# Products that nobody reads, put on TensorE at the ends and starts of stages and inside the self attention of a transformer block

## The edit

A function `keep_busy(into, n)` issues `n` products with the stationary `ones_b` and the moving `mask_q` repeated four times (128x512 bf16), into a bank. Each starts and ends its own accumulation, nothing waits for one and nothing reads the result. It is called in five places of the code: twice at the end of T ahead of an attention (9 and 5), at the start of E (16), at the end of E ahead of an attention (6), in the attention before the second scores (6), and before the turn of the maxima (6). In this program the pair of calls in T runs twice, that in E's start three times, that in E's end twice and each of those in the attention four times: 17 groups and 136 products in all.

```diff
--- before.py
+++ after.py
@@ -1611,6 +1611,12 @@
                         m = turned(bank[b][:, (2 * k + t) * P:(2 * k + t + 1) * P], src(t, k))
                 m.then_inc(last_sem, 1)
 
+            def keep_busy(into, n):
+
+                for _ in range(n):
+                    pe.matmul(into[:].rearrange("p (a k) -> p a k", k=P), ones_b[:],
+                              mask_q[:].unsqueeze(1).broadcast_to([P, 4, P]), start=True, stop=True)
+
             def three(out_, lh, ll, rh, rl, first, last):
 
                 pe.matmul(out_, lh, rh, start=first, stop=False)
@@ -1697,7 +1703,9 @@
                     if i >= 2:
                         down_(i - 2, (i - 2) % NS)
                     if i == PB + 1 and ph["opens"]:
+                        keep_busy(bank[2], 9)
                         rows_turned(ph["opens"], 0)
+                        keep_busy(bank[2], 5)
                         queries(ph["opens"], 0)
                     if listed_late and i < 4:
                         invert(listed_late, INVERTED_LATE[i], INVERTED_LATE[i + 1])
@@ -1709,6 +1717,7 @@
                 pe.drain().then_inc(phase_done["pe"].sem, 1)
 
             def experts(ph):
+                keep_busy(bank[2], 16)
                 pe.wait_ge(table_ready.sem, ph["parts"][0]["table"])
                 if ph["layer"] == 0:
                     pe.wait_ge(raw_split.sem, raw_split.done(NE + 1))
@@ -1792,6 +1801,7 @@
                       spans=spans, end=keep, head=begun, between=between if ph["hosts"] else None)
                 if ph["opens"]:
                     rows_turned(ph["opens"], 0)
+                    keep_busy(bank[2], 6)
                     queries(ph["opens"], 0)
 
             def attention(ph):
@@ -1802,6 +1812,7 @@
                 context(b)
                 self_scores(ph["a"], b, 0)
                 compressed(b)
+                keep_busy(bank[0], 6)
                 self_scores(ph["a"], b, 1)
                 compressed_keys_values(b)
                 self_scores(ph["a"], b, 2)
```

## The computation

```
x = x + 0.5 * ffn(layernorm(x))
x = x + attn(layernorm(x))
x = x + 0.5 * ffn(layernorm(x))

ffn:  logits = x @ router_w.T; the best 2 of 16 experts, softmax of their logits
      out = sum of weight * (silu(x @ gate_e) * (x @ up_e)) @ down_e
      out = out + (silu(x @ sh_gate.T) * (x @ sh_up.T)) @ sh_down.T
attn: initial = x[:, :256]; remaining = x[:, 256:]
      comp = relu(initial @ W1 + b1) @ W2 + b2, mean over groups of 4 rows: 64 rows
      remaining attends to comp (cross attention, 16 heads of 16)
      initial attends to itself, causally; both go through Wo
```

## Baseline

| what | value |
|---|---|
| three runs, median (lowest to highest) | 1738.11 us (1737.92 to 1740.19) |
| the profiled execution, its own time | 1739.81 us |
| its span from first to last instruction | 1738.1 us |
| busy: PE / PEld | 1409.3 (81%) / 1210.5 (70%) us |
| busy: DVE / POOL / ACT | 1058.6 (61%) / 840.7 (48%) / 616.7 (35%) us |
| mean granted clock of TensorE | 0.900 |

### One profiled run, no edit

One profiled execution on the slowest core, in us unless ns is written; L12 is line 12 of the kernel. 1 busy time (PEld: TensorE's weight loads), 2 busy tenths in 40 slices (PEclk: granted clock), 3 DMA queues, 4 the chain that ended last, 5 costly groups with the idle time before them and its releaser, 6 DMA issues. The chain is left out here.

```text
span 1738.1 us, 35672 instructions
## 1 busy us (share of the span) xinstructions
PE 1409.3 (81%) x11274; PEld 1210.5 (70%) x11275; DVE 1058.6 (61%) x3355; ACT 616.7 (35%) x1254; POOL 840.7 (48%) x1060
## 2 busy tenths in 40 slices
PE   3889995999997888888887897799886739799760
PEld 3878894999996657765685567699764529699650
DVE  4687774744446776667867776344577556574433
ACT  2333321444444433343323433244442213244320
POOL 4536858566664210221075003866544434756746
PEclk9999997999999999989897988899988768899885
DMA  3653422556755122412223012256724551366665
GB/s 110 184 168 99 127 74 76 168 171 170 170 168 168 50 74 74 140 50 74 67 94 93 28 56 73 89 180 172 183 86 129 167 171 51 112 159 180 193 190 176
DMA packets 175219, 215.72 MB, mean 124 GB/s; under 512 B 18800, under 2 KB 156144, under 8 KB 175088
## 3 DMA queue, kind: packets, MB, share of 16 engines
q0 software_dynamic: 28416, 77.63, 17.8%
q1 hardware_dynamic: 100976, 92.32, 16.6%
q10 hardware_dynamic: 45696, 44.05, 7.4%
HBM read 119.56 MB, written 94.37 MB: 123 GB/s over the span
## 5 line engine op out<-in xcount | busy, mean ns | idle before, releaser
L775 POOL DMA_INDIRECT rows_and_results<-normalised_by_token,rows_of_slots x336 | 319.5, 951 | 181.2 <-PE bank L1605 104.6
L1385 DVE TENSOR_TENSOR rows_transposed_low<-bank,rows_transposed_high 128x512 fp32r<-128x512 f32 x168 | 115.9, 690 | 248.7 <-ACT rows_transposed_high L894 248.5
L718 POOL DMA_INDIRECT gathered_results<-slot_results,slot x128 | 122.9, 960 | 270.4 <-DVE combined_rows L1444 192.6
L1616 PE MATMUL bank<-expert_gate_up_high,rows_transposed_high 128*128 x672 | 206.6, 307 | 26.2 <-DVE rows_transposed_low L1385 25.4
L790 POOL TENSOR_SCALAR keys_high<-iota,place_in_page_of_choice 128x128 fp32r<-128x128 f32 x96 | 58.6, 610 | 280.6 <-issue 217.3
L1617 PE MATMUL bank<-expert_gate_up_low,rows_transposed_high 128*128 x672 | 191.5, 285 | 0.0
L1618 PE MATMUL bank<-expert_gate_up_high,rows_transposed_low 128*128 x672 | 191.2, 285 | 0.0
L1772 PE MATMUL bank<-expert_down,hidden_work 128*128 x672 | 179.2, 390 | 3.1 <-DVE hidden_work L1401 2.3
L1616 PE MATMUL bank<-rows_transposed_high,shared_gate_up_high 128*128 128x256 f32 x512 | 159.7, 312 | 0.9 <-DVE hidden_work L1118 0.9
L1617 PE MATMUL bank<-rows_transposed_low,shared_gate_up_high 128*128 128x256 f32 x512 | 153.7, 300 | 0.0
L1618 PE MATMUL bank<-rows_transposed_high,shared_gate_up_low 128*128 128x256 f32 x512 | 153.2, 299 | 0.0
(11 more groups left out here) (275 smaller groups left out, 3657.8 us busy)
## 6 DMA issues: line engine op xcount, KB each, us to landing
slot_results<-rows_and_results ACTq DMA_DIRECT2D x168, 256.0 KB, 2.3
partial_sums<-rows_and_results SPq DMA_DIRECT2D x96, 256.0 KB, 2.2
rows_and_results<-partial_sums SPq DMA_DIRECT2D x72, 256.0 KB, 3.7
normalised_by_token<-normalised_rows SPq DMA_DIRECT2D x64, 256.0 KB, 3.1
rows_and_results<-in_L_attn_hidden_states SPq DMA_DIRECT2D x32, 256.0 KB, 3.3
normalised_rows<-partial_sums SPq DMA_DIRECT2D x24, 256.0 KB, 3.1
out<-normalised_rows SPq DMA_DIRECT2D x24, 256.0 KB, 2.6
rows_and_results<-normalised_by_token,rows_of_slots POOLq DMA_INDIRECT x336
```

What stands on the lines that cost most here:

```text
L718: gp.indirect_dma_start(into[:, t, k, :], None, ys[part], bass.IndirectOffsetOnAxis(ap=slot[:, b, k, 2 * i + t:2 * i + t + 1], axis=0))\
L775: gp.indirect_dma_start(rows[:, i % NS, t, :], None, norm_d, bass.IndirectOffsetOnAxis(ap=listed[:, page:page + 1], axis=0))\
L1385: dve.tensor_tensor(flat(xt_l[:, k]), bank[k][:], flat(xt_h[:, k]).bitcast(F32), ALU.subtract)\
L1616: pe.matmul(out_, lh, rh, start=first, stop=False)
```

## On the chip

Run time went down by 0.83%.

The changed kernel is faster: ratio to before **0.9917, 95% interval 0.9893 to 0.9941**. Over 16 runs each the median is 1723.92 us (1714.04 to 1736.17) against 1739.45 us (1732.36 to 1745.55). The forecast was 1723, with a range of 1713 to 1733. By the ratio's interval the gain is 10 to 19 us. The profiled execution took 1728.3 us. Its span is 11.5 us shorter than in the earlier trace rows, at a higher mean clock.

A forecast was written before the change was run, and what follows sets the result against it. No engine is full: TensorE waits on ScalarE and VectorE in a chain, at half clock for a fifth of the span. Terms of 3.5, 0.4, 3.7, 5.8 and 3.0 sum to 16.4, taken as 15 us: 1723, range 1713 to 1733.

The forecast's parts named there:

- end of T, two: Token stages' ends before an attention: turn and query products at full clock, 1.75 us at one, 3.5 together.
- end of E, two: Expert stages' ends before an attention: only the last query products gain, 0.4 us for both.
- before the second scores: In the four attentions: second to third scores all take the first's full-clock time; 0, 1.0, 1.0, 1.7, together 3.7 us.
- before the turn of the maxima, third scores on: In the attentions: turn, scores and next group faster; 2.0 in three, slightly less in the first, 0 in the fourth; 5.8 us.
- expert starts, three: Expert stages' starts: first turn 1.0 us late, first products faster; 1.0 us gained each (-1.6 to 1.2), 3.0 in all.
- less a tenth: Taken off the whole sum because some clock falls were expected to stay: 16.4 to 14.8 us, called 15.
- the 1.2 that was named as a sign: Token stages' ends: VectorE's wait before the attention was to fall from 2.92 to about 1.2 us.
- GpSimd taking over: Fourth attention: GpSimd paces the stage once VectorE has combined a row pair; gains after that point count 0.
- the transfers bind there: Expert starts: transfers set the third pair's arrival, 1123.4 against 1124.35, limiting the gain to 1.0 us each.
- The slower rival: Expert starts: sixteen products wholly at half clock, which does not rise afterwards; 5.2 us slower, 1743; chance 0.05.
- The second rival: Clock held only at long waits, or exponentials and row statistics take up the scores' gain; 1729 to 1733; chance 0.22.
- 17.4 us: Whole kernel: the most everything together could return by the skill page's under 1% rule.

The follow-up runs named there:

- e1: The kernel before with only the two calls in the attention (6 before the second scores, 6 before the turn of the maxima): 1729.88 us, ratio 0.9935.
- e9: The kernel before with only the six products before the turn of the maxima, in the four attentions: 1739.95 us, ratio 0.9985.
- e10: The kernel before with only the six products before the second scores, in the four attentions: 1739.17 us, ratio 0.9975.
- e5: The kernel before with only the calls at the three expert starts, 40 products each in place of 16: 1762.77 us, ratio 1.009.
- e2: The kernel before with only the sixteen products at the start of the three expert stages: 1740.64 us, ratio 1.0001.
- e3: The kernel before with only the calls at the ends of T and E ahead of an attention (9 and 5, and 6): 1735.27 us, ratio 0.9958.
- e6: The changed kernel plus products in token-stage waits and, behind the wait for the maxima, at the fifth and eighth pairs' turns: 1725.29 us, ratio 0.9888.
- e4: The changed kernel with all 136 products kept, each streaming 8 columns in place of 512: 1744.27 us, ratio 1.0004.

## Afterwards

### Why the prediction was right

| term | predicted, us | rows of the changed kernel, us |
|---|---|---|
| end of T, two | 3.5 | 1.70 + 1.81 = 3.5 (first turn to VectorE's start) |
| end of E, two | 0.4 | 0.24 + 0.05 = 0.3 |
| before the second scores | 0, 1.0, 1.0, 1.7 | 0.0, 1.0, 1.0, 1.7 (second to third scores) |
| before the turn of the maxima, third scores on | 2.0, 2.0, 2.0, 0 | 1.8, 1.8, -0.4, 1.2; in e1 1.8, 1.8, 2.0, 1.2 |
| expert starts, three | 1.0 each | 1.2, 0.5, 1.4 (24th pair, after the packing of the list) |
| sum | 16.4, less a tenth | 15.0 |

The mechanism is shown: the clock was held at the places with a call and VectorE's starts moved by what the terms said. That the median came within 1 us of 1723 is partly luck. The gain by the ratio can be anything from 10 to 19 us, the forecast started from a median of three runs that was 1.3 us below that of sixteen, and the single terms are no surer than the falls of one trace: over the six traces without the call, the second to third scores would leave 3.3 us to gain (3.7 in before alone), and the means of the traces with and without both calls give 7.9 us for the attention, where the sum had 3.7 + 5.8 = 9.5.

**The ends of the token stages and the scores** came out as worked out: the waits took the products, the clock stayed at 1.00, and the pieces behind them were those for which VectorE waits. VectorE's wait is 1.73 and not the 1.2 that was named as a sign: the sign put the whole 1.75 into that wait, though by the working 0.45 of it lies earlier. VectorE takes up the turned rows 1.87 us after the turn's start (728.02 - 726.15), where it took 2.34, and the wait gave the other 1.19. The interval, 4.39 after 6.10, has both.

**The turn of the maxima.** The size was right where the clock held (1.99 us to the first masks against 1.8 predicted, and from the turn to the last masks 12.5 in place of 14.2), and a fall in the third attention took 2.4 us back: in e1 the same place gained 2.0, so it is the place of that fall and not the rule. The tenth that was taken off for such falls is 1.6. The two terms of the attention were added as if independent. By the rows of e9 and e10 the later one is (6.1 us alone, from the turn to the last masks), but the earlier one isn't: of its 3.7 us, 2.9 went again behind the open wait. That did no harm since both calls were made.

**The fourth attention.** The 1.2 us behind its third scores was given 0 in the sum. From its start to its masks 2.8 us were gained, and the next stretch, to the third expert turn, is 1.1 longer (214.44 after 213.35). That this is GpSimd taking over, as the sum had it, isn't shown: in the other traces but e5's that stretch takes 211.2 to 217.6 us, with the calls and without. The table's measured sum has the 1.2. Nor is the 1.7 of the scores sure: with no call at that place e2 and e3 have 3.39 us there too.

**Expert starts.** The first turn came 0.07, 0.87 and 0.65 us later after the packing of the list, not 1.0, since the clock rose during the sixteen: they took 5.17, 5.85 and 5.60 us in place of the 6.85 of half clock. The turn at full clock took 0.5 us less. The mean is what was said, the second stage less (0.5); that the transfers bind there wasn't tested. The slower rival (the clock does not rise) fell with these rows, and e5 shows what it would have cost.

**The second rival** (held only at long waits, or exponentials take up the gain) fell: the next group came after 3.07 in place of 3.76 us, 0.7 gained, and 0.75 was predicted.

**What the sum left out.** 15.0 us by terms stand against 11.5 of span. The missing 3.5 are in stages without a call: the first 285 us became 2.9 longer, and in the stretch between first and second attention a fall at 689.6 us that the traces of e1 and e3 don't have made it longer by some 2 to 4 (150.40 against 148.06 and 146.34 there). The median over 16 runs, 15.5 below before, lies nearer to the sum than the one trace does.

The forecast set the Trainium skill's sentence beside the trace ("TensorE: Matmul & The Clock Gate", Part 1: the ramp costs under 1% of a typical span). In the runs, 0.8% came back and e6's 1.1% (0.7 to 1.5), with the clock still at 0.936. The forecast read the sentence too broadly: it is about the ramp, and here the clock falls many times, so 17.4 us was no ceiling. Nor does half clock for a fifth of the span show that the penalty is larger than 1%, since what it costs depends on how much of it is on the path. What the runs gave back is of that size, and it isn't a reason to leave the waits open.

### What to carry to other kernels

Where the granted clock falls after short waits of TensorE, fill the wait ahead of a piece for which another engine waits with products that nobody reads, wide enough to keep TensorE working and short enough to end before the wait does. Put them ahead of the wait that is long, not behind it, as e6 did in the attention. If a wait is filled, fill the open one behind it too, since the fall can move there and take back most of the gain (e10); a later fill pays without the earlier one (e9). Judge it by the intervals between engines at each place, over the traces of several kernels, and not by the mean clock alone, and time it over many runs.

### What the runs showed of the hardware

- The clock fell behind waits of 2.00 and 2.34 us, at the very place where waits of 0.71 and 0.96 left it at 1.00 (e9, e10 and the changed kernel). It is not always down there: behind an unfilled wait of 1.7 to 2.0 us the next scores took full-clock time (up to 3.41 us to the third scores) in 6 of 24 cases. With the six products ahead of them they did in 20 of 20.
- Six products of 8 columns, busy for 0.3 us, don't hold it; six of 512, busy for 1.46, do (e4).
- The same instructions with the same data do not fall at the same places. The first 285 us of a trace, where little differs between kernels, took 283.9 to 292.9 us over these traces (without e5's, whose own products make it longer), and one kernel's runs spread over 13 us before the change and 22 after. A lower time went with a higher mean clock: 0.928 in the run of 1714.04 us, 0.915 in that of 1736.17. What decides where a fall lands is open.
